# Rotary queries of an attention layer kept feature-major, as products with cosines and sines over 128 partitions

## The diff under test

Rotary queries are projected with their features on partitions (the weights are the stationary operand, 512 query rows the moving one). ScalarE copies each projected group to SBUF, and VectorE makes four products from it: for each head of the pair, the 64 features times the cosines go to partitions 0 to 63 of that head's query tile, and the 64 features times the sines to partitions 64 to 127. Each product is one VectorE instruction, one after each of slots 4 to 7. The keys carry the rest of the rotation: their 128 rows are (k1c - k2s, k2c + k1s, k2c + k1s, k2s - k1c), written by three VectorE instructions instead of two, and they are stored once. The DMA transposes of the rotary queries are gone, as is one of the six TensorE transposes of each of the 16 latent blocks.

```diff
@@ -143,8 +143,9 @@
     sin = np.sin(f).astype(np.float32).reshape(16, 128, 32).transpose(1, 0, 2)
     d["cos_k"] = np.ascontiguousarray(cos).reshape(128, 512)
     d["sin_k"] = np.ascontiguousarray(sin).reshape(128, 512)
-    d["cos_q"] = np.ascontiguousarray(cos[:, 8:]).reshape(128, 256) * np.float32(SCALE)
-    d["sin_q"] = np.ascontiguousarray(sin[:, 8:]).reshape(128, 256) * np.float32(SCALE)
+    for name, table in (("cos_q", np.cos(f)), ("sin_q", np.sin(f))):
+        own = table.astype(np.float32)[1024:].T * np.float32(SCALE)
+        d[name] = np.ascontiguousarray(np.tile(own, (4, 1)))
     m = np.zeros((128, 256), np.float32)
     m[:, 0:128] = np.where(np.arange(128)[None, :] > np.arange(128)[:, None], NEG, 0.0)
     if h == 0:
...
@@ -216,13 +216,14 @@
         oT = at("oT", [128, 32 * NT], BF16, R1)
         c_kvT = at("c_kvT", [128, 4 * SEQ], BF16, R2)
         c_qT = at("c_qT", [128, 12 * NT], BF16, R3)
-        krT = at("krT", [128, 2 * SEQ], BF16, R4)
+        krT = at("krT", [128, SEQ], BF16, R4)
+        cosq = at("cosq", [128, NT], F32, R4 + 4 * KB)
 
 
         ckv_row = [at(f"ckv_row{k}", [128, 512], BF16, R3 + 20 * KB + KB * k) for k in range(2)]
-        kr_pad = [at(f"kr_pad{k}", [128, 192], BF16, R3 + 22 * KB + 384 * k) for k in range(2)]
+        kr_row = [at(f"kr_row{k}", [128, 128], BF16, R3 + 22 * KB + 384 * k) for k in range(2)]
         ckv_row += [at(f"ckv_row{k}", [128, 512], BF16, R3 + 14 * KB + KB * k) for k in range(2, 4)]
-        kr_pad += [at(f"kr_pad{k}", [128, 192], BF16, R3 + 18 * KB + 384 * k) for k in range(2, 4)]
+        kr_row += [at(f"kr_row{k}", [128, 128], BF16, R3 + 18 * KB + 384 * k) for k in range(2, 4)]
         kr_a = at("kr_a", [128, 64], F32, R3 + 22 * KB + 768)
         kr_b = at("kr_b", [128, 64], F32, R3 + 22 * KB + 1024)
         stats = at("stats", [128, 48], F32, R3 + 22 * KB + 1280)
@@ -237,11 +238,9 @@
         wqr = [at(f"wqr{k}", [128, 1536], BF16, R5 + 10 * KB + 3 * KB * k) for k in range(2)]
         kn = [at(f"kn{k}", [128, SEQ], BF16, R5 + 16 * KB + 4 * KB * k) for k in range(2)]
         qn = [at(f"qn{k}", [128, NT], BF16, R5 + 24 * KB + 2 * KB * k) for k in range(2)]
-        qr = [at(f"qr{k}", [128, NT], BF16, R5 + 28 * KB + 2 * KB * k) for k in range(2)]
+        qr = [at(f"qr{k}", [128, NT], BF16, R5 + (44, 46, 28, 30)[k] * KB) for k in range(4)]
         v = [at(f"v{k}", [128, SEQ], BF16, R5 + 32 * KB + 4 * KB * k) for k in range(2)]
-        qr_a = at("qr_a", [128, 512], F32, R5 + 40 * KB)
-        qr_b = at("qr_b", [128, 512], F32, R5 + 42 * KB)
-        qr_row = [at(f"qr_row{k}", [128, 512], BF16, R5 + 44 * KB + KB * k) for k in range(2)]
+        q_rope = [at(f"q_rope{k}", [128, 512], F32, R5 + 40 * KB + 2 * KB * k) for k in range(2)]
         o_row = [at(f"o_row{k}", [128, 512], BF16, R5 + 48 * KB + KB * k) for k in range(2)]
         P, PT = [], []
         off = R5 + 52 * KB
...
@@ -398,6 +393,10 @@
 
             return n + 2 if n < 2 else own_groups_done(n - 2) + 2
 
+        def queries_rotated(h, half):
+
+            return 8 * (h // 2) + 4 * half + 2 + 2 * (h % 2)
+
         blk = top.enter_context(nc.Block())
 
 
@@ -443,17 +442,16 @@
                 sp.wait_ge(a_norm, u - 5)
                 load_half(u)
             sp.dma_start(out=cosq[:], in_=cos_q[:]).then_inc(att_ld, 16)
-            sp.dma_start(out=sinq[:], in_=sin_q[:]).then_inc(att_ld, 16)
             sp.dma_start(out=mask[:], in_=mask_d[:]).then_inc(att_ld, 16)
             sp.wait_ge(a_cp, 36)
             sp.wait_ge(a_cp3, 28)
             sp.dma_start(out=xn_scr.rearrange("(k p) n -> p k n", p=128),
                          in_=xnT_own[:].rearrange("p (k n) -> p k n", k=32)).then_inc(xs_st, 16)
+            sp.wait_ge(a_prod, 32)
+            sp.dma_start(out=sinq[:], in_=sin_q[:]).then_inc(att_ld, 16)
 
         @blk.gpsimd
         def _(gp):
-            for k in range(4):
-                gp.memset(kr_pad[k][:], 0.0).then_inc(pad_set, 1)
             gp.wait_ge(xa_ld[2], 16)
             for k in range(8):
                 gp.dma_start(out=wkv_bf[:, 2304 * k:2304 * k + 2304].rearrange("p (k m) -> p k m", k=8),
@@ -494,9 +492,7 @@
                 ac.wait_ge(a_tr, t + 1)
                 ac.copy(c_kvT[:].rearrange("p (m n) -> p m n", m=4)[:, :, pos * 128:pos * 128 + 128],
                         ps_tr[:, 0:512].rearrange("p (m n) -> p m n", m=4))
-                ac.copy(krT[:].rearrange("p (m n) -> p m n", m=2)[:, :, pos * 128:pos * 128 + 128],
-                        ps_tr[:, 512:768].rearrange("p (m n) -> p m n", m=2)
-                        ).then_inc(a_trcp, 1)
+                ac.copy(krT[:, pos * 128:pos * 128 + 128], ps_tr[:, 512:640]).then_inc(a_trcp, 1)
 
             def copy_rows(t):
                 for q in range(3 if t < 4 else 2, 4):
@@ -567,24 +563,27 @@
                 ve.wait_ge(a_kv, t + 1)
                 if t >= 4:
                     ve.wait_ge(a_tr, t - 3)
-                kb, pad = latent_banks(t)[1], kr_pad[t % 4]
+                kb, row = latent_banks(t)[1], kr_row[t % 4]
                 ve.tensor_copy(ckv_row[t % 4][:, 288:512], kb[:, 0:224]).then_inc(a_rowb, 1)
                 ct = cosk[:, 32 * t:32 * t + 32].unsqueeze(1).broadcast_to([128, 2, 32])
                 st = sink[:, 32 * t:32 * t + 32].unsqueeze(1).broadcast_to([128, 2, 32])
                 kr = kb[:, 224:288].rearrange("p (a n) -> p a n", a=2)
                 if t == 0:
                     ve.wait_ge(tab_ld, 32)
-                    ve.wait_ge(pad_set, 4)
                 if t >= 1:
-                    ve.wait_ge(a_rope, 2 * t)
+                    ve.wait_ge(a_rope, 3 * t)
                 ve.tensor_tensor(kr_a[:].rearrange("p (a n) -> p a n", a=2), kr, ct, ALU.mult
                                  ).then_inc(a_prod, 1)
                 ve.tensor_tensor(kr_b[:].rearrange("p (a n) -> p a n", a=2), kr, st, ALU.mult
                                  ).then_inc(a_prod, 1)
                 ve.wait_ge(a_prod, 2 * (t + 1))
-                ve.tensor_tensor(pad[:, 64:96], kr_a[:, 0:32], kr_b[:, 32:64], ALU.subtract
+                ve.tensor_tensor(row[:, 0:32], kr_a[:, 0:32], kr_b[:, 32:64], ALU.subtract
                                  ).then_inc(a_rope, 1)
-                ve.tensor_tensor(pad[:, 96:128], kr_a[:, 32:64], kr_b[:, 0:32], ALU.add
+                ve.tensor_tensor(row[:, 96:128], kr_b[:, 32:64], kr_a[:, 0:32], ALU.subtract
+                                 ).then_inc(a_rope, 1)
+                ve.tensor_tensor(row[:, 32:96].rearrange("p (a n) -> p a n", a=2),
+                                 kr_a[:, 32:64].unsqueeze(1).broadcast_to([128, 2, 32]),
+                                 kr_b[:, 0:32].unsqueeze(1).broadcast_to([128, 2, 32]), ALU.add
                                  ).then_inc(a_rope, 1)
 
             def copy_rows(t, q):
@@ -700,14 +699,13 @@
             def transpose_latent(t):
                 pe.wait_ge(a_row, t + 1)
                 pe.wait_ge(a_rowb, t + 1)
-                pe.wait_ge(a_rope, 2 * (t + 1))
+                pe.wait_ge(a_rope, 3 * (t + 1))
                 if t >= 1:
                     pe.wait_ge(a_trcp, t)
                 for m in range(4):
                     pe.transpose(ps_tr[:, m * 128:m * 128 + 128],
                                  ckv_row[t % 4][:, m * 128:m * 128 + 128], ident[:])
-                pe.transpose(ps_tr[:, 512:640], kr_pad[t % 4][:, 64:192], ident[:])
-                pe.transpose(ps_tr[:, 640:768], kr_pad[t % 4][:, 0:128], ident[:]).then_inc(a_tr, 1)
+                pe.transpose(ps_tr[:, 512:640], kr_row[t % 4][:], ident[:]).then_inc(a_tr, 1)
 
             pe.wait_ge(const_ld, 32)
             for t in range(2):
@@ -840,13 +838,10 @@
             def project_r(j, hf):
                 out = take_bank()
                 pe.wait_ge(wqr_ld[j % 2], 16 * (j // 2 + 1))
-                for u in range(4):
-                    rt = 4 * hf + u
-                    for K in range(12):
-                        mm = pe.matmul(out[:, u * 128:u * 128 + 128],
-                                       c_qT[:, K * NT + rt * 128:K * NT + rt * 128 + 128],
-                                       wqr[j % 2][:, K * 128:K * 128 + 128],
-                                       start=(K == 0), stop=(K == 11))
+                for K in range(12):
+                    mm = pe.matmul(out, wqr[j % 2][:, K * 128:K * 128 + 128],
+                                   c_qT[:, K * NT + hf * 512:K * NT + hf * 512 + 512],
+                                   start=(K == 0), stop=(K == 11))
                 mm.then_inc(pj_mm, 1)
 
             def scores(h, p):
@@ -856,23 +851,22 @@
                 if s >= 2:
                     pe.wait_ge(s_exp, s - 1)
                 keys = kn[h % 2]
-                rope = krT[:, (h % 2) * SEQ:(h % 2) * SEQ + SEQ]
                 q_n = qn[h % 2][:, p * 128:p * 128 + 128]
-                q_r = qr[(h // 2) % 2][:, p * 128:p * 128 + 128]
```

(101 more changed lines are left out.)

## What the kernel has to compute

```python
# x: (4, 2048, 4096) f32; H=32 heads, q_lora 1536, kv_lora 512, d_nope=d_v=128, d_rope=64
xn = layernorm(x)
c_q    = xn @ w_q_down                              # (b, s, 1536)
q_nope = (c_q @ w_q_up_nope) as heads of 128
q_rope = rope((c_q @ w_q_up_rope) as heads of 64)
c_kv   = xn @ w_kv_down                             # (b, s, 512)
k_rope = rope(xn @ w_k_rope)                        # (b, s, 64), shared by all heads
# rope(x) = concat([x1*cos - x2*sin, x1*sin + x2*cos]), x1, x2 = the halves of 32
q_lat  = einsum('bhsd,hdr->bhsr', q_nope, wuk)
scores = (q_lat . c_kv + q_rope . k_rope) / sqrt(192), causal
out    = softmax(scores) @ c_kv, through wuv per head, then @ w_out
g      = silu(xn @ dequantised(qweight).T + bias)
return x + out * g
```

## The kernel as it stood

| | before |
|---|---|
| time, median of 3 runs | 2126.85 us (2125.43 to 2348.19) |
| profiled execution, its own time | 2128.21 us |
| profiled execution, span of the slowest core | 2126.6 us (cores 2119.5 to 2126.6) |
| TensorE busy (matmuls) | 2069.8 us, 97% |
| TensorE weight loads busy | 1201.8 us, 57% |
| VectorE busy | 1046.0 us, 49% |
| ScalarE busy | 690.4 us, 32% |
| chain of waits | TensorE 94%, DMA 4%, issue 1% |

### One profiled run, no edit

How to read it: one execution, slowest core, us unless ns; L and a number is a source line. 1 busy time by engine, 2 the same in 40 slices (tenths; PEclk the granted TensorE clock), 3 DMA queues, 4 the chain that set the end, 5 groups by cost and what they waited for, 6 DMA issues and landing times.

```text
span 2126.6 us, 40458 instructions; the slowest of 8 cores (2119.5 to 2126.6 us)
## 1 busy us (share of the span) xinstructions
PE 2069.8 (97%) x14842; PEld 1201.8 (57%) x15070; DVE 1046.0 (49%) x2214; ACT 690.4 (32%) x1065; POOL 91.5 (4%) x148
## 2 busy tenths in 40 slices
PE   4999999999999999999999999999999999999999
PEld 3787444666666666666666654444444444444444
DVE  5674000566666666666666654333444433344433
ACT  4575101455555555555555530000000000000000
POOL 1000000000000000000000010000000000000000
PEclk9999999999999999999999999999999999999999
DMA  9858942688988888998988899999898899889974
GB/s 253 243 199 182 186 74 46 130 128 137 137 138 137 137 137 137 136 137 136 137 136 129 139 257 221 207 189 188 197 191 192 195 198 194 189 189 188 197 175 107
DMA packets 586047, 352.37 MB, mean 166 GB/s; under 512 B 482688, under 2 KB 518144, under 8 KB 580224
## 3 DMA queue, kind: packets, MB, share of 16 engines
q1 hardware_dynamic: 521008, 227.59, 53.6%
q0 software_dynamic: 46272, 88.61, 25.8%
q10 hardware_dynamic: 18576, 33.56, 4.8%
HBM read 284.09 MB, written 25.17 MB: 145 GB/s over the span
## 4 chain that ended last, share of the span: by engine, by line
PE 94%; DMA 4%; issue 1%; DVE 0%; ACT 0%; SPq 0%; POOL 0%; ACTq 0%; DVEq 0%; POOLq 0%
PE ps_all L1387 21%; PE ps_all L1358 18%; PE ps_all L757 8%; PE ps_all L814 7%; PE ps_all L877 6%; PE ps_all L893 6%; PE ps_all L834 5%; PE ps_all L876 5%; PE ps_all L823 5%; PE ps_all L846 4%; PE ps_ka L693 2%; PE ps_kb L695 2%; PE ps_all L942 2%; DMA PT<-P 1%; DMA wkv_bf<-wkv_t 1%
## 5 line engine op out<-in xcount | busy, mean ns | idle before, releaser
L1358 PE MATMUL ps_all<-oT,wo_r 128*128 128x512 bf16 x1788 | 400.8, 379 | 1.9
L1089 DVE TENSOR_REDUCE negm<-ps_all 128x1 f32<-128x2048 f32 (+7 forms) x256 | 347.7, 1358 | 85.2 <-PE ps_all L877 70.8
L1162 ACT ACTIVATE P<-ps_all,negm 128x2048 bf16<-128x2048 f32 (+7 forms) x256 | 312.2, 1221 | 188.7 <-DVE negm L1089 183.7
L1358 PEld LDWEIGHTS ps_all<-oT,wo_r 128*128 128x128 bf16 x1824 | 178.5, 98 | 215.2 <-issue 0.2
L1431 ACT ACTIVATE g_t<-ps_all,bias 128x512 f32<-128x512 f32 x64 | 44.0, 687 | 780.8 <-PE ps_all L1387 741.5
L1473 DVE TENSOR_TENSOR g_t<-ps_all,g_t 128x512 f32<-128x512 f32 x63 | 43.6, 692 | 493.4 <-ACT g_t L1431 493.4
L1463 DVE TENSOR_SCALAR w_nat<-q_st,scz 128x128 bf16<-128x128 int32 x1024 | 268.4, 349 | 17.9 <-PE ps_x L929 14.8
L877 PE MATMUL ps_all<-krT,qr 128*128 128x512 bf16 (+1 forms) x640 | 224.4, 359 | 3.3
L876 PE MATMUL ps_all<-kn,qn 128*128 128x512 bf16 (+1 forms) x576 | 205.2, 356 | 1.3 <-ACT P L1162 1.3
L1086 DVE TENSOR_TENSOR ps_all<-ps_all,mask_sb 128x256 f32<-128x256 f32 x256 | 110.1, 430 | 165.3 <-PE ps_all L877 158.8
L814 PE MATMUL ps_all<-c_qT,wh 128*128 128x512 bf16 x736 | 174.4, 379 | 1.7
(11 more groups left out here) (102 smaller groups left out, 2125.6 us busy)
## 6 DMA issues: line engine op xcount, KB each, us to landing
q_st<-q_t SPq DMA_DIRECT2D x62, 1024.0 KB, 6.9
xa<-x_ln SPq DMA_DIRECT2D x32, 1024.0 KB, 8.1
wo_r<-wout_t POOLq DMA_DIRECT2D x64, 512.0 KB, 7.1
wh<-wh_t POOLq DMA_DIRECT2D x32, 640.0 KB, 8.7
x_t<-x_res ACTq DMA_DIRECT2D x64, 256.0 KB, 4.5
out_own<-x_t ACTq DMA_DIRECT2D x63, 256.0 KB, 3.8
wqd_bf<-wqd_t POOLq DMA_DIRECT2D x12, 1024.0 KB, 11.1
xn_scr<-xnT_own SPq DMA_DIRECT2D x1, 8192.0 KB, 53.7
```

The lines of the kernel that those rows point to most:

```text
L1089: ve.tensor_reduce(negm[h % 2][:, p:p + 1], ps_all[:, 512 * fb:512 * fb + 256 * (i + 1)], axis=AX.X, op=ALU.max, negate=True).then_inc(s_m ...
L1162: ac.activation(P[p % 4][:, 0:256 * (i + 1)], ps_all[:, 512 * fb:512 * fb + 256 * (i + 1)], AF.Exp, bias=negm[h % 2][:, p:p + 1], accum_ou ...
L1358: mm = pe.matmul(bank(P_BANKS[u % 6]), wo_r[k][:, (K % 16) * 128:(K % 16) * 128 + 128], oT[:, K * NT + hf * 512:K * NT + hf * 512 + 512], ...
```

## On the chip

Run time went up by 1.2%.

| | before | after |
|---|---|---|
| undisturbed runs | 2125.4 and 2126.9 us | 2142.9 and 2144.2 us |
| profiled execution, span of the slowest core | 2126.6 us | 2141.3 us |
| spans of all cores | 2119.5 to 2126.6 us | 2135.0 to 2141.3 us |
| TensorE / VectorE / ScalarE busy | 2069.8 / 1046.0 / 690.4 us | 2082.7 / 1067.5 / 708.4 us |
| chain of waits | TensorE 94%, DMA 4% | TensorE 90%, DMA 3%, VectorE 3%, ScalarE 1% |

The change made the kernel slower: the ratio of the times is 1.0115, with a 95% interval of 1.008 to 1.0151. The runs of the table are 17 us apart, a ratio of 1.008, and the slowest cores of the two profiles 14.7 us. The ratio of 1.0115 takes in a run of the changed kernel of 2168.6 us, in which four cores were 17 us or more behind the other four at a lower clock; further runs, of 2164.6 and 2348.2 us before and 2359.7 us after, are not compared.

The account below looks back on a forecast made before the run. TensorE was taken to bound the attention stage, busy 312.5 of 320 us. The sum was 2126.85 - 2.6 (rotary projections) - 0.9 (first-stage transposes) + 1 (waits at slot 0) = about 2124 us, range 2117 to 2132 us.

Parts of the forecast that it names:

- a way to about 2145 us: 64-partition products writing to other partitions than they read take 1.4 us, not 0.69; every head waits about 0.7 us at slot 0.
- TensorE's own saving: Attention: 12 products of 512 columns take 2.60 us against 2.68 for 48 of 128; 0.08 us per group, 2.6 us in all.
- The first stage: 16 transposes of 128 columns go, at 0.056 us each: 0.9 us saved where TensorE is also nearly full.
- That the DMA transposes of the queries lay behind no wait of TensorE: The 32 DMA transposes and their landing held up no TensorE wait, so dropping them gives nothing.
- VectorE's products: Four 512-element products per group at 692 ns take 2.8 us against 2.2 now, about 18 us more; VectorE has room.
- the delay and the slack: Next head's slot 0: maxima of slots 6 and 7 pushed back 0.3 us against 0.35 us slack; about 1 us lost in all.

## Afterwards

### Why the prediction was wrong

The prediction was 2124 us, with a range of 2117 to 2132; the kernel took 2143 us in its plain runs. The loss has two causes of about the same size: one stall, by which the first head is 9.0 us longer and which the prediction put at nothing, and a wait of 0.34 us in each later head, 10.0 us in all, which the prediction put at about 1 us.

The prediction also named a way to about 2145 us, near what was measured: VectorE products of 1.4 us instead of 0.69. The nearness is chance, since the products took 0.68 us.

**TensorE's own saving: right in the attention.** The forecast was that a rotary projection of 12 products of 512 columns takes 0.08 us less than one of 48 products of 128. With VectorE's products moved out of the way and nothing else changed, a head takes 26.60 us against 26.69 before, 0.09 us less. By the Trainium skill, page "TensorE: Matmul & The Clock Gate", section "Wait — 56ns, not 53.3ns?", a product at the 2.4 GHz level takes 55.6 ns from start to start at 128 columns and 215.7 ns at 512. The trace agrees: the old projection took 2.68 / 48 = 0.056 us for each product, and a group of 12 products of 512 columns 2.60 / 12 = 0.217 us.

**The first stage: the saving was there, and pauses took most of it back.** 0.9 us was expected from 16 dropped transposes, at 0.056 us each. One block's transposes on core 5, before and after, each with the product that follows:

```profile
119.56 0.39 PE L707 MATMUL ps_tr<-ident,ckv_row 128*128 128x128 bf16 x4
...
119.89 0.29 PE L693 MATMUL ps_ka<-wkv_bf,xnT_own 128*128 128x288 bf16 x1
```

```profile
122.55 0.39 PE L706 MATMUL ps_tr<-ident,ckv_row 128*128 128x128 bf16 x4
...
122.83 0.29 PE L692 MATMUL ps_ka<-wkv_bf,xnT_own 128*128 128x288 bf16 x1
```

A block held TensorE for 0.33 us before and holds it for 0.28 us after, as forecast. But the stretch with 15 of the 16 blocks, from the first of these transposes to the first product of the latent queries, is 116.4 us before and 116.3 after. TensorE's pauses there, counted as what its starts are apart beyond the usual 0.056 us (128 columns) and 0.123 us (288 columns), grew on core 5 from 3.6 to 4.3 us; the longest of them, a wait for ScalarE's normalised rows, from 0.75 to 0.93 us. VectorE, which also copies TensorE's results in this stretch and now writes the keys with three instructions, was busy for 81.6 us instead of 79.7. That this is what lengthened the pauses was not tested.

**That the DMA transposes of the queries lay behind no wait of TensorE, so that their absence gives nothing: this step failed, by 9.0 us.** TensorE did not stand for them, but they came first. Without them the first DMA transpose of the kernel is the one of the first probabilities, and it is issued 0.45 us ahead of a weight load of 640 KB. On core 5 that transpose took 18.9 us to land, the issue of the third held its queue for 12.5 us, and TensorE stood for 11.2 us (8.3 to 11.2 us over the eight cores). Head 0, the first of the 32, went from 28.5 to 37.5 us. Two runs show what it takes. With a single unused DMA transpose put back 13 us ahead of the first one of probabilities, head 0 took 30.1 us. With the weight load held back until the values of two slots were done, and no such transpose, it took 24.91 us on every core with complete records. So the full stall needs both, a first transpose and a load beside it. The second run also shows that the kernel before paid for the same meeting in its head 0, 3.6 us as the difference of 28.5 and 24.91. What inside the DMA makes a first transpose so much worse off when it meets a load was not shown. By the Trainium skill, page "DMA: Bandwidth & Descriptors", section "Queues, rings and completion order", each DMA engine goes round the queues packet by packet; that fits a transpose and a load that hold each other up. But it can't be the whole of it: in the later heads transposes meet loads of the same 640 KB again, and from 425 us on none took over 9.7 us to land on core 5 of the changed kernel.

A part of the loss in head 0 is TensorE's clock. The engine stood, and then worked on at the lower level of 1.2 GHz. Two stretches of core 5 in the kernel after:

```profile
400.00:410.00 10.00, 2.87 (x19) 2.15 (x20) 0.00 (x0) 1.63 (x2) 0.00 (x0) 0.54 1.15 91
410.00:420.00 10.00, 10.00 (x86) 6.27 (x85) 6.38 (x9) 4.72 (x9) 0.00 (x0) 0.95 0.32 61
```

The third number from the right is the granted clock: 0.54 in the stretch of the stall, 0.95 behind it. The clock fell to its lower level at 400.8 us, while TensorE stood, and rose again at 411.0. With the stall gone, in the run with the weight load held back, it was 1.00 from 380 to 410 us. The first 16 products after the wait took 1.87 us, where the same 16 take 1.06 us in a later head. Over the 3.9 us of work until the clock rose that makes an estimated 1.7 us, worked out from these two durations.

**VectorE's products: the duration and the place right, the delay and the slack mis-sized, by 9 us over the kernel.** The prediction took 692 ns for each of the four products per head; they measured 681 and 687 ns on average (cosines and sines). It also named the right place of harm, the last score bank of the next head's slot 0, which waits for slot 7's exponentials. (A slot is the work on one block of 128 query rows, eight to a head, 0 to 7; the products followed slots 4 to 7.) It had 0.35 us of slack there, 0.3 us of delay, and about 1 us for the whole kernel. Both figures were off, and the 0.3 us was an estimate with no working behind it. The kernel before, core 6, around the start of a head at 626.97:

```profile
622.79 1.49 DVE L1089 TENSOR_REDUCE negm<-ps_all 128x1 f32<-128x1280 f32 x1 [0.29 <-PE ps_all L877]
...
624.80 0.43 DVE L1086 TENSOR_TENSOR ps_all<-ps_all,mask_sb 128x256 f32<-128x256 f32 x1 [0.52 <-PE ps_all L877]
...
626.71 1.11 ACT L1162 ACTIVATE P<-ps_all,negm 128x1024 bf16<-128x1024 f32 x1
...
626.97 0.38 PE L876 MATMUL ps_all<-kn,qn 128*128 128x512 bf16 x1
```

The kernel after, core 5, around the start of a head at 635.25:

```profile
630.25 0.69 DVE L1052 TENSOR_TENSOR qr<-q_rope,sinq 64x512 bf16<-64x512 f32 x1
...
630.86 0.42 DVE L1062 TENSOR_TENSOR ps_all<-ps_all,mask_sb 128x256 f32<-128x256 f32 x1
...
631.38 1.49 DVE L1065 TENSOR_REDUCE negm<-ps_all 128x1 f32<-128x1280 f32 x1
...
632.90 0.69 DVE L1052 TENSOR_TENSOR qr<-q_rope,cosq 64x512 bf16<-64x512 f32 x1
...
633.62 0.43 DVE L1062 TENSOR_TENSOR ps_all<-ps_all,mask_sb 128x256 f32<-128x256 f32 x1
...
635.25 0.38 PE L870 MATMUL ps_all<-kn,qn 128*128 128x512 bf16 x1
...
635.53 1.11 ACT L1139 ACTIVATE P<-ps_all,negm 128x1024 bf16<-128x1024 f32 x1 [0.50 <-DVE negm L1065]
...
636.54 0.19 ACT L1139 ACTIVATION_READ_ACCUMULATOR P<-ps_all,negm 128x1 f32 x1
...
636.88 0.38 PE L870 MATMUL ps_all<-kn,qn 128*128 128x512 bf16 x1 [0.17 <-ACT P L1139]
```

Counted from the head's start, slot 7's mask was added at -2.17 us before and at -1.63 us after, and its exponentials began at -0.26 and at +0.28. The delay is 0.54 us, not 0.3, because it adds up: the product after slot 5 holds up slot 6, whose maxima begin 0.31 us later than before (-4.18 and -3.87), and the one after slot 6 starts late by that and holds up slot 7 in turn. The slack is less than the gap of 0.35 us that the timeline shows, since TensorE starts 0.15 us after the exponentials' end (636.73 to 636.88) even when it waits for nothing else: 0.35 - 0.15 = 0.20 us. 0.54 - 0.20 = 0.34 us per head, and the last bank indeed starts 1.63 us into the head, where it was 1.29 us. Less the 0.09 us that TensorE saves, a head would be 0.25 us longer; it measured 0.24. With the same four products put after slots 4 and 7, and nothing else changed, the 31 waits of TensorE for exponentials shrank to 2, and the thirty later heads fell from 806.9 to 796.9 us.

**Nothing else of this size was missing from the sum.** With the unused transpose and the moved products together the kernel took 2125.7 us against 2128.2 for the kernel before on the same chip, a ratio of 0.9987 (0.9977 to 0.9997). The idea of the change is thus worth about the 3 us that were forecast for it (2.5 us between these two medians). The stall and the placing of the products lost 9.0 and 10.0 us, from which TensorE's saving in the thirty later heads comes off (799.4 before against 796.9 us with the products moved, 2.5 us). That leaves 16.5 us of the 17 measured.

### What to carry to other kernels

A transfer that no engine waits for can still matter by coming first: before one is removed, look at which transfer of its queue becomes the first, what else is issued within a microsecond of it, and who waits for that. When work goes into the gaps of an engine that is far from full (VectorE here, busy for 206 of 320 us), follow one round of the loop by the timeline and add up the delays from slot to slot; and from the slack that the timeline shows, take off the time that the waiting engine needs to start. 0.3 us in a loop of 30 rounds is 10 us.

### What the runs showed of the hardware that was not expected

- A first DMA transpose that met a load of 640 KB landed up to 18.9 us after its issue, where the median of 250 is 4.6 us; with one small transpose 13 us ahead of it the first took 11.9 us, and without the load 4.6 us (all on core 5).
- A VectorE product of two f32 tiles of 512 elements in SBUF, on 64 partitions, took 671 to 690 ns (core 5), against 692 ns on average for one on 128 partitions from PSUM. The two of the four products that are written to the other 64 partitions than they are read from averaged 685 and 687 ns, the two that are not 674 and 689: the shift cost nothing that shows in this spread.
- A product of TensorE that waited for ScalarE's exponentials began 0.14 to 0.15 us after their end in all 30 heads in which it waited (core 5).
